# The 32 products of an inverse permutation read their moving operand twice

**Trace summary.** How to read it: one execution, slowest core, us unless ns; L and a number is a source line. 1 busy time by engine, 2 the same in 40 slices (tenths; PEclk the granted TensorE clock), 3 DMA queues, 4 the chain that set the end, 5 groups by cost and what they waited for, 6 DMA issues and landing times.

```text
span 176.8 us, 3874 instructions
## 1 busy us (share of the span) xinstructions
PE 152.4 (86%) x1092; PEld 133.3 (75%) x1092; DVE 109.8 (62%) x372; ACT 87.0 (49%) x210; POOL 108.4 (61%) x130
## 2 busy tenths in 40 slices
PE   0899898888895969946799999999999988999970
PEld 0688897776552428405799999999999988999960
DVE  1287899987687995223476667767766556542430
ACT  2238988664601033216576666666666644534310
POOL 0346468885454000477777778878777777777444
PEclk9999999999999999585699999999999999999998
DMA  5999999823020600765645343444444442411101
GB/s 163 258 339 319 323 403 423 361 102 126 15 109 0 247 0 6 300 241 165 184 151 183 108 170 113 136 149 165 166 165 162 154 161 65 172 49 44 48 15 29
DMA packets 10059, 28.69 MB, mean 162 GB/s; under 512 B 2373, under 2 KB 2768, under 8 KB 9393
## 3 DMA queue, kind: packets, MB, share of 16 engines
q1 hardware_dynamic: 7858, 23.98, 36.9%
q0 software_dynamic: 2176, 4.40, 9.3%
HBM read 14.15 MB, written 4.39 MB: 105 GB/s over the span
## 4 chain that ended last, share of the span: by engine, by line
PE 58%; DVE 16%; issue 9%; ACT 7%; DMA 4%; POOL 2%; POOLq 1%; SPq 0%; ACTq 0%; DVEq 0%
PE banks L1123 17%; PE banks L1100 9%; PE banks L1102 9%; PE banks L1101 9%; ACT prob L503 5%; PE banks L1110 4%; DVE bn L661 3%; DMA rows<-x_rows,gather_at 2%; PE banks L987 2%; PE banks L1083 2%; PE banks L976 2%; DMA cst<-in_const 2%; PE banks L968 2%; DVE banks L632 1%; DVE x L666 1%
## 5 line engine op out<-in xcount | busy, mean ns | idle before, releaser
L430 POOL DMA_INDIRECT rows<-x_rows,gather_at x34 | 38.1, 1122 | 27.3 <-DVE gather_at L889 17.2
L437 POOL DMA_INDIRECT out_rows<-rows,scatter_at x34 | 39.0, 1147 | 14.3 <-issue 9.7
L909 DVE TENSOR_TENSOR u<-banks,sa 128x512 f32<-128x512 f32 x34 | 23.5, 692 | 31.1 <-PE banks L1102 24.1
L1100 PE MATMUL banks<-hthi,whi 128*128 128x256 f32 x120 | 36.3, 303 | 2.2 <-DVE htlo L918 2.2
L1101 PE MATMUL banks<-hthi,wlo 128*128 128x256 f32 x120 | 35.0, 292 | 0.0
L1102 PE MATMUL banks<-htlo,whi 128*128 128x256 f32 x120 | 35.0, 291 | 0.0
L1123 PE MATMUL banks<-w2s,u 128*128 x272 | 33.7, 276 | 1.3 <-DVE u L909 1.0
L1123 PEld LDWEIGHTS banks<-w2s,u 128*128 128x128 f32 x272 | 31.9, 192 | 1.7 <-issue 1.7
L1100 PEld LDWEIGHTS banks<-hthi,whi 128*128 128x128 f32 x120 | 24.0, 200 | 2.8 <-DVE htlo L918 2.7
L572 ACT ACTIVATE sa<-banks 128x512 f32<-128x512 f32 x30 | 17.8, 593 | 16.8 <-PE banks L1102 16.0
L1101 PEld LDWEIGHTS banks<-hthi,wlo 128*128 128x128 f32 x120 | 24.1, 201 | 0.0
(11 more groups left out here) (114 smaller groups left out, 230.8 us busy)
## 6 DMA issues: line engine op xcount, KB each, us to landing
wexp<-w1s SPq DMA_DIRECT2D x19, 512.0 KB, 3.1
w1s<-in_w SPq DMA_DIRECT2D x4, 1024.0 KB, 15.2
x_rows<-x SPq DMA_DIRECT2D x8, 264.0 KB, 2.3
xs<-in_x SPq DMA_DIRECT2D x8, 256.0 KB, 6.2
w2s<-in_w SPq DMA_DIRECT2D x1, 2048.0 KB, 23.6
ctxt<-in_ctx_t SPq DMA_DIRECT2D x4, 308.0 KB, 6.0
ctxk<-in_ctx_k SPq DMA_DIRECT2D x4, 308.0 KB
rows<-x_rows,gather_at POOLq DMA_INDIRECT x34, 3.1
```

The lines of the kernel that those rows point to most:

```text
L430: pool.indirect_dma_start(rows[:, t, :], None, x1_rows, bass.IndirectOffsetOnAxis(gather_at[:, t:t + 1], 0)).then_inc(loaded, 16)
L437: pool.indirect_dma_start(out, bass.IndirectOffsetOnAxis(scatter_at[:, t:t + 1], 0), rows[:, t, 0:D], None, bounds_check=TOKENS - 1, oob_i ...
L909: dve.tensor_tensor(rows_u[:, odd, i * F:(i + 1) * F], ps_gate[at][:, :], sa[:, at, :], ALU.mult).then_inc(v_u, 1)
L1100: pe.matmul(to, hi[:, cols], hthi[:, odd, :], start=True, stop=False)
```

**Starting point.**

- median of three runs: 179.34 us (179.12 to 180.22)
- profiled execution, its own time: 178.71 us
- its span: 176.8 us
- TensorE busy: 152.4 us (86%)
- VectorE busy: 109.8 us (62%)
- GpSimd busy: 108.4 us (61%)
- ScalarE busy: 87.0 us (49%)
- TensorE in the chain that ended last: 58%
- mean granted clock: 0.959
- gathers of `rows`, median from issue to landing: 3.1 us

**Computes.**

```python
x = x + _L0_xattn_ref(ctx, ctx, _layernorm(x), mask, W_merge, b_merge)
h = _layernorm(x).reshape(-1, 128)
route = softmax(h @ router_w + router_b)
max_prob, max_ind = max(route), argmax(route)          # one of 8 experts per token
for e in range(8):
    a, g = split(h @ w1[e])                            # 128 -> 2 x 512
    y = silu(a) * g @ w2[e]                            # 512 -> 128
    out = where(max_ind == e, y, out)
x = x + out * max_prob
```

**Change tried.** Each of the 32 products gets a moving operand with one more dimension, of stride zero: both halves of `amat` are read twice, 184 columns in place of 92, into twice the columns of the bank. The operand's dimensions are copy, half, tile, so columns 0 to 91 of the bank hold what they held, and 92 to 183 hold the same once more, which no later step reads. The rest of the kernel is untouched.

```diff
             for b in range(B):
                 if b in BCUTS:
                     pe.wait_ge(v_bm, BCUTS.index(b) + 1)
-                last = pe.matmul(ps_inv[:, 0:2 * TPAD], bmat[:, :, b], amat[:, :, :, b], start=(b == 0), stop=(b == B - 1))
+                twice = amat[:, :, :, b].unsqueeze(1).to_broadcast([P, 2, 2, TPAD])
+                last = pe.matmul(ps_inv[:, 0:4 * TPAD], bmat[:, :, b], twice, start=(b == 0), stop=(b == B - 1))
             last.then_inc(p_inv, 1)
```

**Predicted.** The prediction took a chain of the 32 products, VectorE steps, indirect gathers and first expert unit to bound the kernel. Sum: 179.3 + 2.2 (slower products) - 0.8 (given back) = 180.7 us, range 178.9 to 184.0.

**Outcome.** Slower: a run takes 2.6% more time than it did.

The kernel with the products doubled took 183.3 us (median of six runs, 182.14 to 184.53), the kernel before 179.7 us in the six runs beside it (178.98 to 180.22). The ratio over paired runs is 1.0256, with a 95% interval of 1.0207 to 1.0305; the quotient of the two medians is 1.020. The change made the kernel slower, by some 3.6 to 4.6 us. The profiled execution took 182.78 us with a span of 181.0 us, 4.2 us over the span before.

What follows compares the result with a forecast made beforehand.

Steps and rivals of the forecast that it cites:

- the products lie on the path: The 32 products, VectorE steps, gathers and first expert unit form the bounding chain; VectorE waits 3.2 us for the last product.
- reading, and not the clock, sets the pace: In the 32 products, operand reads at a 64-byte stride set the 170 ns each, at granted clock 1.00 or 0.50.
- The price of the reading: 128 weight plus 92 moving columns at 0.77 ns each; a product with 184 moving columns takes 240 ns.
- the term that the forecast put at 2.2 us: Time added by the 32 doubled products: 32 x 70 ns = 2.2 us.
- the columns don't set the pace: Eight products fit a microsecond at either granted clock, so the array's column count was said not to set their pace.
- a read of the moving operand alone: Rival for the 32 products: the moving read alone sets 170 ns, each doubles, 5.4 us added, time near 184 us.
- the likeliest case: The forecast total of 180.7 us: 179.3 before, plus 2.2 for the products, less 0.8 given back.
- 0.8 us is given back by faster landing and by the clock: A later second gather meets less DMA traffic, and a later first unit runs more products at full clock: 0.8 us off.
- the products that nobody reads, issued behind the 32, cost nothing: Filler products fill TensorE from 72 to 77 us; the gather lands only at 78.9 us, so they add nothing.

**Why the prediction was wrong.**

**The main cause.** The 32 products read their moving operand at a stride of 64 bytes, and a column so read costs 1.67 ns: with 92, 184 and 276 columns a product took 170, 323 and 477 ns. Doubling the columns made the products 4.9 us later, GpSimd's first gather 5.3 us later (0.3 us of it from upstream), and the row of indirect DMAs that starts there carried 4.2 us of it to the end. With the same 184 columns side by side a product took 142 ns.

**That the products lie on the path: right.** The forecast put the products on the chain to the end, as VectorE waits for the last of them. That wait went from 3.2 to 8.1 us, and the first gather moved with it. With 92 columns and the products merely started 5.7 us late, the last result came within 0.1 us of the changed kernel's in the profiled execution, in part by differences that cancelled; two executions took 181.9 and 182.6 us and two 186.7 and 187.0.

**That reading, and not the clock, sets the pace: right. The price of the reading: wrong, and this is the step that failed.** The forecast shared the 170 ns out over weights and moving columns alike, 0.77 ns for each of 220, and so priced a doubled product at 240 ns and the whole at 2.2 us. The weights have next to no part in it: their loads took 147 ns before and 148 after, and stood idle between products afterwards. With 92 moving columns side by side and weights still strided the pace was 76 to 78 ns where nothing was waited for. The moving read makes up nearly all of the time, 1.67 ns a column and 16 ns beside it, and the term that the forecast put at 2.2 us is 4.9 us. That the columns don't set the pace was drawn from rows at two clocks; they show that the array's rate doesn't set it, but the number of moving columns does, through their reading. The forecast named a read of the moving operand alone as its rival, with 5.4 us added and a time near 184 us. The time was 183.3 us, inside the range of 178.9 to 184.0, but the likeliest case, 180.7 us, had 1.4 us of a change that was 3.6 to 4.6 us. The Trainium skill, "SBUF — State Buffer", in the section on the DMA port swizzle, says that SBUF is read in lines of 16 bytes and that each access that crosses to a new line pays a penalty. These elements lie 64 bytes apart, each on a line of its own, and the traces agree, with 1.67 ns against 142 / 184 = 0.77 ns a column for neighbours, at mostly half clock; no run here tried a stride between the two.

**That 0.8 us is given back by faster landing and by the clock: right about both places, wrong about the end.** The second gather landed in 2.52 us and not 4.35, and part of the first unit ran at full clock, so its results came only 2.5 us late, 2.8 us less than the first gather. But this head start is lost again. GpSimd issues 34 gathers and 16 scatters back to back up to the last gather, in 73.57 us before and 72.36 after. TensorE takes 4.88 us a pair and GpSimd 5.1 us or more for the four issues of one, so TensorE catches up with it, and from ScalarE's copy of the last pair's rows to the last result the same 22.3 us pass in both. The forecast followed the first gather to the first unit and stopped; it had to follow the engine that issues it. What the row gave back is 1.2 us: 0.9 because GpSimd's issues, many of which meet a subtraction on VectorE, were stretched by 9.9 us and not 10.8, the rest in gaps. That the forecast's 0.8 us is near it is luck. With 2.1 us more work on TensorE the stretching fell to 6.7 us in the profiled execution (179.4 us), and the last scatter came 3.4 us sooner, not later; of the other three executions one was as short and two took 183.4 and 184.7 us. The stretching agrees with the Trainium skill, "GPSIMD Engine Reference", section "1. Specifications", by which GpSimd shares its SBUF interfaces with VectorE and contends with VectorE instructions of two SBUF inputs, as that subtraction is one.

**That the products that nobody reads, issued behind the 32, cost nothing: right.** They ended at 80.8 us, 2.5 us before TensorE was next used.

**What stays open.** The main cause, the strided read, is shown by runs. That GpSimd's row carries the delay on is read from the traces: ten copies of 0.30 us set into it lengthened it by 1.1 us, but the kernel's time did not change beyond its scatter. Why two of the four runs with late products took 4 to 5 us more, and why the runs with more TensorE work spread from 179.4 to 184.7 us, wasn't seen; the traces are of the shorter ones. That the subtraction and the issue of an indirect DMA collide is read from their starts, and no run removed one of them.

**What to carry to other kernels.**

Before a matmul's cost is counted in columns, look at the stride of its moving operand: at 64 bytes a bf16 column cost 1.67 ns at 1.2 and at 2.4 GHz, so that 92 columns took 170 ns, and side by side 77 ns at 1.2 GHz. And before the layout is turned round, price the stores: VectorE's went from 0.93 to 7.2 us here, and with the 184 columns side by side the kernel took 185.2 us. When a delay starts a long row of work on a side engine, carry it along that row to its last item that someone waits for. An early arrival at the first item says little of the end.

**What was not expected of the hardware.**

An indirect DMA that GpSimd issues kept it 0.94 to 1.08 us by itself (the first of the row 1.24) and up to 2.06 us if it started just behind VectorE's 1.22 us subtraction with two SBUF inputs; in the kernel before, the time beyond 0.98 us sums up to 10.8 us before the last gather. A copy of 0.30 us between two such issues lengthened the row by 0.17 us only. More work on TensorE, 2.1 us, went with an end 3.4 us sooner in the profiled execution, where the two met less often; that the added work was what changed their beat is argued, not shown. Stores of 1,472 bf16 elements 184 bytes apart took 7.2 us on VectorE and 7.35 us on ScalarE, 4.9 and 5.0 ns an element, against 0.93 and 1.52 us side by side; the two engines stored at the same time in both cases.
